# Four PSUM banks for the first gate and up tiles, silu written into the ring, and a shorter gap between the two score passes

## The chip, the cores and the metric

The kernel runs on one core of one Trainium2 chip. The metric is the device time of one launch in microseconds (us). It is written by hand: every engine has its own instruction stream, and all order between engines comes from semaphores.

## What is computed

Eight sequences (b = 0..7) pass through a block. A token mixer (attention-free: `exp(k)`, a 256 x 256 matrix of exponentials, a sigmoid gate) makes 256 image tokens of width 256; 128 text tokens are gathered from an embedding table, which gives T = 384 tokens. Then comes attention with 16 heads of width 16, relative positions in a window of 4 on either side, and last a mixture of 8 experts that are all computed, weighted by a router:

```
h = concat(layernorm(mixer(x)), W_E[x_txt] * 16)
h = h + attention(norm(h))            # scores = q k^T + band(q rel_k); softmax; p v + band(p) rel_v; Wo
w = routing_weights(norm(h))          # [T, 8]
out = h + sum_e w[:, e] * ((silu(x2 @ Wg[e]) * (x2 @ Wu[e])) @ Wd[e])     # x2 = norm(h), 256 hidden units each
```

## The kernel before, in words

**Tiles.** An expert has two tiles of 128 hidden units, so there are 16 tiles n = 0..15. For each, TensorE (PE) makes a gate tile and an up tile (`hidden_tile`): six matmuls each of 128 x 384, since activations and weights are split in a high and a low part. The gate tile goes to PSUM bank 6 (`G`), the up tile to bank 7 (`U`). ScalarE (ACT) writes silu of the gate to one buffer `silu`; VectorE (DVE) multiplies it by the up tile into a ring of six tiles (`hidden_tiles`, four in `hT` and two in `scratch`). `down` multiplies an expert's two ring tiles by its `w_d` for one of three token tiles i; `accumulate` on DVE adds the weighted result to `res`. Downs use banks 4 and 5 (`D`), but while the second score pass runs they use bank 7 ("spare").

**Order.** The experts of sequence b - 1 are spread as filling through the stages of sequence b. Every engine walks the same list, which `schedule` writes: the stages in turn, and between them filling from strings. In these `h` is a whole gate or up tile (two half tiles of three matmuls), `g` a half tile, and `p` one down for one token tile (two matmuls, recorded as four). A product (`hidden`) or `accumulate` is put on DVE's list before the next tile or down begins. `rounds` runs the list for b = 0 without experts, as a loop for b = 1..6, once more for b = 7, and then the experts of the last sequence by themselves. A period is one b with filling; there are seven.

**Stages of one period.** The mixer (bank 1 holds its sums, then `mix_out`); its norm (`mix_norm`, DVE and GpSimd (POOL)), with the router of b - 1 between; a second norm (`norm_stats`, `norm_scale`) and its transposes (`turn_norm`, L721); projections (`project_qk`, L814; `project_rel`, `project_v`); q and k are stacked by DMAs, and the relative scores go through DRAM and come back as a band that ACT and DVE copy (`L1095`, `L1321`). Then the **first score pass**: 24 items (`maxima`), each with four matmuls (L853, L858) and a row maximum on DVE (L1327) over two banks; items alternate over banks 0-1 and 2-3. After item 13 and after item 23 the maxima are turned and negated (`negate`: L721 into bank 5, ACT, DVE L1332, then DMAs). Then the **second score pass**: 24 items (`attend`), each two matmuls (L897), two band additions on DVE (L1348), an exponential on ACT (L1123); three pairs of banks rotate, the third pair is banks 4-5. `values` (L914) follows them. Then the output is turned (`turn_outputs`, L721; DVE L1356, L1358), the weights' band comes back through DRAM, and the output projection ends the attention (`residual`, L954).

**Waits that matter below.** Gate tile n waits for silu n - 1, up tile n for product n - 1. Silu n waits for product n - 1, since there is one `silu` buffer. Product n waits for the downs that free its ring slot. A first down of an expert waits for that expert's two products.

## Time and profile before

| | us |
|---|---|
| three timed runs | 1176.19, 1181.3 (median), 1184.11 |
| the profiled execution | 1182.4 |
| its span in the trace | 1179.7 |
| PE busy | 1001.1 (85%) |
| DVE busy | 745.0 (63%) |
| ACT busy | 516.6 (44%) |
| POOL busy | 262.4 (22%) |

The span is the time from the first to the last recorded instruction; 2.7 us lie around it. By the first matmul of the mixer (L741) the periods begin at 147.7, 285.7, 420.9, 558.0, 695.3, 830.8 and 967.8 us; the experts of the last sequence run alone from 1104.8 us. A group line gives the busy time, the mean of one instruction, and the idle time of the engine just ahead of it with what ended it.

### The profile page before, as it was taken

The page shows a single profiled execution, that of the slowest core. Times are in us where ns is not written, and L with a number is a line of the kernel's source. Part 1 is how long each engine was busy: PE and PEld are TensorE (multiplying, and loading weights), DVE is VectorE, ACT ScalarE, POOL GpSimd, SP SyncE. Part 2 cuts the span into 40 slices and gives each one's busy share as a digit, 9 for nine tenths or more (in the row PEclk, how much of TensorE's full clock was granted, in tenths as well). Part 3 has the DMA queues.
Part 4 walks back from the last instruction along what each step waited for, and adds up shares of the span by engine and source line. Part 5 has one row for each costly group of instructions (what it writes and reads, how often), then busy time and mean ns, then how long its engine had stood idle before and what let it go on. Part 6 is the DMA issues. An engine that isn't in the chain of part 4 may idle for free. (4 is left out here: it accounts for less than half of the span.)

```text
span 1179.7 us, 16827 instructions
## 1 busy us (share of the span) xinstructions
PE 1001.1 (85%) x5532; PEld 722.5 (61%) x5532; DVE 745.0 (63%) x1632; ACT 516.6 (44%) x836; POOL 262.4 (22%) x293
## 2 busy tenths in 40 slices
PE   4456689989898898989898898988889898988798
PEld 3221377637775577637776387746777377754687
DVE  5465366865578565883668655884658746785443
ACT  1264325662266523772256523664146622565210
POOL 1368131050211322040310402122210502113000
PEclk9778799999999999999999999999999999999799
DMA  7384205211070204202061101602042020702000
GB/s 149 96 208 143 43 5 131 58 32 29 7 161 19 41 20 108 61 19 56 5 156 31 38 23 38 131 19 41 19 109 61 21 53 5 169 2 43 14 1 14
DMA packets 100540, 70.16 MB, mean 59 GB/s; under 512 B 67659, under 2 KB 91723, under 8 KB 100331
## 3 DMA queue, kind: packets, MB, share of 16 engines
q1 hardware_dynamic: 99461, 68.43, 25.3%
q0 software_dynamic: 384, 1.05, 0.3%
q14 instruction: 39, 0.32, 0.1%
q8 instruction: 16, 0.26, 0.1%
q10 hardware_dynamic: 640, 0.10, 0.1%
HBM read 34.37 MB, written 16.31 MB: 43 GB/s over the span
## 5 line engine op out<-in xcount | busy, mean ns | idle before, releaser
L1609 POOL TENSOR_TENSOR bands<-scratch,one 64x432 f32<-64x432 f32 x128 | 119.2, 932 | 361.2 <-ACT scratch L1123 355.6
L1123 ACT ACTIVATE scratch<-S 128x768 f32<-128x768 f32 x192 | 154.8, 812 | 69.7 <-DVE S L1348 57.3
L1162 ACT ACTIVATE silu<-S 128x384 f32<-128x384 f32 x128 | 62.8, 491 | 278.9 <-PE S L983 185.7
L1327 DVE TENSOR_REDUCE maxima<-S 128x2 f32<-128x768 f32 x192 | 176.1, 951 | 10.1 <-PE S L858 7.9
L1348 DVE TENSOR_TENSOR S<-S,bands 64x144 f32<-64x144 f32 x384 | 154.7, 403 | 35.6 <-PE S L897 24.9
L1101 ACT ACTIVATE scratch<-scratch 32x240 bf16<-32x240 bf16 x224 | 145.2, 648 | 3.3
L1005 PE MATMUL S<-w_d,hT 128*128 128x256 f32 x576 | 136.4, 381 | 9.6 <-DVE res L1483 9.6
L853 PE MATMUL S<-k_st,q_st 128*128 128x384 bf16 x384 | 107.7, 336 | 29.2 <-ACT scratch L1095 11.5
L1005 PEld LDWEIGHTS S<-w_d,hT 128*128 128x128 f32 x576 | 107.2, 190 | 27.1 <-DVE res L1483 10.2
L897 PE MATMUL S<-q_st,k_st 128*128 128x384 bf16 x384 | 92.2, 335 | 21.8 <-ACT scratch L1123 20.5
L983 PE MATMUL S<-x_hi,wu_hi 128*128 128x384 f32 x256 | 77.5, 384 | 38.1 <-DVE hT L1471 33.8
L1483 DVE SCALAR_TENSOR_TENSOR res<-S,wgt,res 128x256 f32<-128x256 f32 x168 | 75.8, 480 | 49.1 <-PE S L1005 48.2
L1471 DVE TENSOR_TENSOR hT<-silu,S 128x384 f32<-128x384 f32 x96 | 52.9, 551 | 82.5 <-PE S L983 69.8
L914 PE MATMUL S<-scratch,v_one 128*17 128x384 f32 x768 | 83.9, 518 | 13.0 <-ACT scratch L1123 12.9
L897 PEld LDWEIGHTS S<-q_st,k_st 128*128 128x128 bf16 x384 | 26.9, 98 | 100.4 <-ACT scratch L1123 77.3
L858 PE MATMUL S<-scratch,ident_b 128*128 128x132 bf16 (+1 forms) x384 | 86.0, 224 | 0.0
L853 PEld LDWEIGHTS S<-k_st,q_st 128*128 128x128 bf16 x384 | 37.6, 98 | 77.9 <-issue 28.6
L983 PE MATMUL S<-x_lo,wg_hi 128*128 128x384 f32 x256 | 77.0, 361 | 0.0
L983 PE MATMUL S<-x_lo,wu_hi 128*128 128x384 f32 x256 | 75.9, 356 | 0.0
L983 PE MATMUL S<-x_hi,wg_hi 128*128 128x384 f32 x256 | 75.9, 379 | 0.0
L983 PEld LDWEIGHTS S<-x_hi,wu_hi 128*128 128x128 f32 x256 | 42.4, 194 | 50.5 <-DVE hT L1471 40.9
L1511 POOL TENSOR_TENSOR rstd<-mv,eps 128x3 f32<-128x3 f32 (+1 forms) x24 | 4.6, 193 | 290.7 <-DVE mv L1212 290.6
(185 smaller groups left out, 1659.3 us busy)
## 6 DMA issues: line engine op xcount, KB each, us to landing
bands<-d_band_s SPq DMA_DIRECT2D x16, 864.0 KB, 8.7
q_st<-scratch SPq DMA_DIRECT2D x48, 192.0 KB
k_st<-scratch SPq DMA_DIRECT2D x48, 192.0 KB, 3.1
d_band_w<-bands SPq DMA_DIRECT2D x32, 240.0 KB, 3.8
scratch<-d_band_t SPq DMA_DIRECT2D x32, 120.0 KB, 3.2
out<-scratch SPq DMA_DIRECT2D x8, 384.0 KB, 2.6
x_in<-in_x SPq DMA_DIRECT2D x8, 256.0 KB, 3.6
w_d<-in_L_ffn_Wg SPq DMA_DIRECT2D x2, 1024.0 KB, 8.9
```

The lines of the kernel that those rows point to most:

```text
L853: pe.matmul(S[:, bank, PAD:PAD + T], q_st[:, h, i * P:(i + 1) * P], k_st[:, h, :], start=True, stop=False, skip_group_check=True)
L858: mm = pe.matmul(S[:, bank, at + w0:at + w1], ident_b[:], band_h[:, i, h, w0:w1], start=False, stop=True, skip_group_check=True)
L897: mm = pe.matmul(S[:, 2 * (n % 3) + l, PAD:PAD + T], k_st[:, h, i * P:(i + 1) * P], q_st[:, h, :], start=True, stop=True)
L914: mm = pe.matmul(S[32 * l:32 * l + VC, 6, 0:T], v_one[:, i, h, :], p_t[:, h % PTS, i, :], start=(i == VALUE_TILES[0]), stop=(i == VALUE_TI ...
L983: mm = pe.matmul(dst[:, 0:T], ws[:, e, k, m * P:(m + 1) * P], xs[:, k, :], start=(j == 0), stop=(j == 3 * KT - 1), skip_group_check=True)
L1005: mm = pe.matmul(down_at(i, spare), hidden_tiles[(FT * e + m) % R_TILES][:, i * P:(i + 1) * P], w_d[:, e, m, :], start=(m == 0), stop=(m = ...
L1101: turned_band = nc.scalar.activation(spread_band(c, heads), loaded_band(c, heads), ACT.Copy)
L1123: nc.scalar.activation(dst, S[:, c0:c0 + 2, PAD:PAD + T], ACT.Exp).then_inc(exp_done.sem, 1)
L1327: dve.tensor_reduce(dst, S[:, c0:c0 + 2, PAD:PAD + T], AX, ALU.max).then_inc(max_done.sem, 1)
L1348: dve.tensor_tensor(win, win, band, ALU.add).then_inc(sc_add.sem, 1)
L1483: dve.scalar_tensor_tensor((out_st if last else res)[:, i], down_at(i, spare), wgt[:, i, e:e + 1], res[:, i], ALU.mult, ALU.add).then_inc( ...
L1609: nc.gpsimd.tensor_tensor(bands[rows, :, :, 2 * pair:2 * pair + 2].rearrange("p i w h -> p h i w"), win, one[rows].unsqueeze(2).unsqueeze( ...
```

## The change

It has four parts. (1) Gate and up tiles 1, 3 and 5 go to banks 4 and 5, the others stay in banks 6 and 7. Up to tile 6 a gate or up tile therefore waits for the silu or product of the tile two before it, not one; tile 1 waits for the router's exponential, which is what read bank 5 last. The first down of expert 0 waits for six products where it waited for two. (2) Silu is written straight into the ring slot, and DVE multiplies in place; the wait for a free slot moves from DVE to ACT, and silu no longer waits for the product before it. (3) The strings move filling: one down more ahead of the first pass, four downs and 22 half tiles in the first pass (before, three and 20), none between the passes (before, one tile and three downs), the second pass has its six downs behind items 1, 3, 6, 11, 17 and 23 (before 2, 4, 6, 11, 17 and 23), the last of them ahead of `values`, and one down more follows behind the second pass. (4) At b = 0 POOL fills `k_st` and `q_st` before it waits for the gathered text rows, not after.

```diff
@@ -88,16 +88,17 @@
 FILL_MIX = [("residual", ""), ("mix_in", ""), ("turn_x2", ""), ("mix_sums", ""), ("router", "h"),
             ("mix_out", ""), ("router_zone", "h"), ("mix_norm", "h"), ("router_rank", "hh"),
             ("norm_stats", "h"), ("norm_scale", ""), ("rank_sum", "hhh"), ("turn_norm", "h"), ("router_pick", ""),
-            ("project_qk", ""), ("project_rel", "h"), ("project_v", "hppphppp")]
-FILL_MAXIMA = "." + 6 * "g" + "ppp" + 14 * "g"
+            ("project_qk", ""), ("project_rel", "h"), ("project_v", "hppphpppp")]
+FILL_MAXIMA = 6 * "g" + "pppp" + 12 * "g" + "hh"
 WEIGHTS_MAXIMA, WEIGHTS_ATTEND = (10, 18), (2, 12)
 VALUE_TILES = (2, 0, 1)
-FILL_NEGATE = "hppp"
-FILL_ATTEND = {2: "p", 4: "p", 6: "p", 11: "p", 17: "p", 23: "p"}
-FILL_OUT = [("turn_outputs", "hhh"), ("turn_attn", "hhhhhpp"), ("turn_weights", "ppp"), ("rel_values", "p")]
+FILL_NEGATE = ""
+FILL_ATTEND = {1: "p", 3: "p", 6: "p", 11: "p", 17: "p", 23: "p"}
+FILL_OUT = [("turn_outputs", "hhh"), ("turn_attn", "hhhhhppp"), ("turn_weights", "ppp"), ("rel_values", "p")]
 FILL_ROUTER = "hhh"
 FILL_REST = 9 * "h" + 5 * "ppphhhh" + "ppp" + "ppp" + "ppp"
 R_TILES = 6
+OTHER_BANKS = (1, 3, 5)
 R_DIST = 4
 ZONE_LO = float(np.float32(0.5 - np.log(4.0 / 3.0)))
 ZONE_HI = 0.5
@@ -181,7 +182,6 @@
         x2_hi = sb("x2_hi", [P, KT, T], F32R)
         x2_lo = sb("x2_lo", [P, KT, T], F32R)
         wgt = sb("wgt", [P, TT, NE])
-        silu = sb("silu", [P, T])
         hT = sb("hT", [P, 4, T])
         stat = sb("stat", [P, TT, 6])
         mv = sb("mv", [P, TT, 2])
@@ -363,13 +363,13 @@
                 name, t, half = halves.pop(0)
                 if half == 0:
                     flush()
+                assert t < R_TILES or seen["down"] >= 2 * ((t - R_TILES) // FT + 1)
                 held = 0
                 if name == "up" and half == 0 and state["spare"] and not state["in_attend"]:
                     held, state["spare"] = state["spare"], 0
                 steps.append((name, t, half, held))
                 if name == "up" and half:
                     seen["up"] += 1
-                    assert t < R_TILES or seen["down"] >= 2 * ((t - R_TILES) // FT + 1)
                     late.append(("hidden", t))
             def down_tile():
@@ -442,13 +442,15 @@
                 if n == ITEMS - 1:
+                    fill(FILL_ATTEND.get(n, ""))
                     steps.append(("values", AH // GRP - 1, VALUE_TILES[0], dict(at_start)))
                 g, at = divmod(n - 7, 6)
                 if g >= 0 and at < TT:
                     steps.append(("values", g, VALUE_TILES[at], dict(at_start)))
                 if n >= 9 and (n - 9) % 6 == 0:
                     steps.append(("copy", (n - 9) // 6))
-                fill(FILL_ATTEND.get(n, ""))
+                if n < ITEMS - 1:
+                    fill(FILL_ATTEND.get(n, ""))
                 if not ffn and n in WEIGHTS_ATTEND:
                     steps.append(("more_weights", len(WEIGHTS_MAXIMA) + WEIGHTS_ATTEND.index(n)))
             if not ffn:
@@ -499,6 +501,17 @@
         def spread_band(c, heads):
             return band_h[c * BR:(c + 1) * BR, :, heads, c * BR:c * BR + WR]
+
+        def gate_bank(n):
+
+            return S[:, 4] if n in OTHER_BANKS else G
+
+        def up_bank(n):
+            return S[:, 5] if n in OTHER_BANKS else U
+
+        def before_in_bank(n):
+
+            return n - 1 if n <= max(OTHER_BANKS) + 1 else n
         def down_at(i, spare):
@@ -975,8 +988,10 @@
             def hidden_tile(f, n, half, dst, hi, lo, done, free):
                 e, m = n // FT, n % FT
-                if n and half == 0:
-                    pe.wait_ge(free.sem, free.at(f, n))
+                if before_in_bank(n) > 0 and half == 0:
+                    pe.wait_ge(free.sem, free.at(f, before_in_bank(n)))
+                elif n == OTHER_BANKS[0] and half == 0:
+                    pe.wait_ge(r_act.sem, r_act.at(f, 1))
                 terms = [(ws, xs, k) for ws, xs in ((hi, x2_hi), (hi, x2_lo), (lo, x2_hi)) for k in range(KT)]
                 for j in range(3 * half, 3 * half + 3):
                     ws, xs, k = terms[j]
@@ -986,17 +1001,17 @@
                     mm.then_inc(done.sem, 1)
             def gate(f, n, half, held):
-                hidden_tile(f, n, half, G, wg_hi, wg_lo, gate_pe, silu_done)
+                hidden_tile(f, n, half, gate_bank(n), wg_hi, wg_lo, gate_pe, silu_done)
             def up(f, n, half, held):
                 if held:
                     pe.wait_ge(acc_done.sem, acc_done.at(f, acc_of(held)))
-                hidden_tile(f, n, half, U, wu_hi, wu_lo, up_pe, h_done)
+                hidden_tile(f, n, half, up_bank(n), wu_hi, wu_lo, up_pe, h_done)
             def down(f, e, i, spare, ups):
                 part = i // 2
                 if i == 0 or spare:
-                    pe.wait_ge(h_done.sem, h_done.at(f, ups if spare else FT * (e + 1)))
+                    pe.wait_ge(h_done.sem, h_done.at(f, ups if spare else max(FT * (e + 1), max(OTHER_BANKS) + 1)))
                 if i == 0 and e == 0:
                     pe.wait_ge(r_act.sem, r_act.at(f, 1))
                 if e and i != 1:
@@ -1157,9 +1172,10 @@
                 if half == 0:
                     return
                 act.wait_ge(gate_pe.sem, gate_pe.at(f, n + 1))
-                if n:
-                    act.wait_ge(h_done.sem, h_done.at(f, n))
-                nc.scalar.activation(silu[:], G[:, 0:T], ACT.Silu).then_inc(silu_done.sem, 1)
+                if n >= R_TILES:
+                    act.wait_ge(down_pe.sem, down_pe.at(f, 2 * ((n - R_TILES) // FT + 1)))
+                nc.scalar.activation(hidden_tiles[n % R_TILES], gate_bank(n)[:, 0:T], ACT.Silu
+                                     ).then_inc(silu_done.sem, 1)
             rounds(act, {"mix_in": mix_in, "prepare": prepare, "turn_norm": turn_norm,
                          "project_qk": project_qk, "project_rel": project_rel, "maxima": maxima,
@@ -1466,9 +1482,8 @@
             def hidden(f, n):
                 dve.wait_ge(silu_done.sem, silu_done.at(f, n + 1))
                 dve.wait_ge(up_pe.sem, up_pe.at(f, n + 1))
-                if n >= R_TILES:
-                    dve.wait_ge(down_pe.sem, down_pe.at(f, 2 * ((n - R_TILES) // FT + 1)))
-                dve.tensor_tensor(hidden_tiles[n % R_TILES], silu[:], U[:, 0:T], ALU.mult).then_inc(h_done.sem, 1)
+                tile = hidden_tiles[n % R_TILES]
+                dve.tensor_tensor(tile, tile, up_bank(n)[:, 0:T], ALU.mult).then_inc(h_done.sem, 1)
             def accumulate(f, e, part, spare):
                 dve.wait_ge(down_pe.sem, down_pe.at(f, 2 * e + part + 1))
@@ -1527,18 +1542,19 @@
             def mix_sums(b):
+                if not later(b):
+
+                    ones = float(np.frombuffer(np.uint32(0x3F803F80).tobytes(), np.float32)[0])
+                    for st, value in ((k_st, ones), (q_st, 0.0)):
+                        nc.gpsimd.memset(st[:].rearrange("p h t -> p (h t)").bitcast(F32), value
+                                         ).then_inc(pool_consts, 1)
+                    pool.wait_ge(pool_consts, 7 + len(NEVER_WRITTEN))
+
                 pool.wait_ge(txt_loaded.sem, txt_loaded.at(b, 1))
                 if later(b):
                     pool.wait_ge(res_ready.sem, res_ready.at(b - 1, TT))
                 nc.gpsimd.tensor_tensor(hid[:, IT], txt_row[:], root_e[:].broadcast_to([P, E]), ALU.mult
                                         ).then_inc(hid_ready.sem, 1)
-                if not later(b):
-
-                    ones = float(np.frombuffer(np.uint32(0x3F803F80).tobytes(), np.float32)[0])
-                    for st, value in ((k_st, ones), (q_st, 0.0)):
-                        nc.gpsimd.memset(st[:].rearrange("p h t -> p (h t)").bitcast(F32), value
-                                         ).then_inc(pool_consts, 1)
-                    pool.wait_ge(pool_consts, 7 + len(NEVER_WRITTEN))
             def mix_out(b):
                 root(b, mix_dve, 8 + 2 * IT, mix_root, IT)
```

PE's order ahead of the first score pass, in the loop (L1005 and L1020 are downs, L983 and L998 gate or up tiles, L853 and L866 the first item's matmul; `[waits ...]` names semaphores). Before:

```order
L983 MATMUL S<-x_hi,wu_lo 128x384 x2
L1001 REGISTER_ALU [waits h_done]
L1005 MATMUL S<-w_d,hT 128x256 [waits r_act]
L1005 MATMUL S<-w_d,hT 128x256 x5
...
L1003 REGISTER_ALU
L1005 MATMUL S<-w_d,hT 128x256 [waits acc_done]
L1005 MATMUL S<-w_d,hT 128x256
L841 ISA
```

After:

```order
L998 MATMUL S<-x_hi,wu_lo 128x384 x2
L1014 REGISTER_ALU
L1020 MATMUL S<-w_d,hT 128x256 [waits r_act,h_done]
L1020 MATMUL S<-w_d,hT 128x256 x5
...
L1018 REGISTER_ALU
L1020 MATMUL S<-w_d,hT 128x256 [waits acc_done]
L1020 MATMUL S<-w_d,hT 128x256
L1018 REGISTER_ALU [waits h_done]
L1020 MATMUL S<-w_d,scratch 128x256 [waits acc_done]
L1020 MATMUL S<-w_d,scratch 128x256
L854 ISA
```

The seventh down (it reads ring tiles in `scratch`) now stands ahead of the first item and waits for an accumulation; the first down's `h_done` is now a count of six.

PE's order between the two passes, in the loop (L721 and L734 turn the maxima, L897 and L910 are the second pass). Before:

```order
L721 MATMUL S<-ident,maxima 8x128 [waits neg_dve]
L721 MATMUL S<-ident,maxima 8x128 x2
L983 MATMUL S<-x_hi,wu_hi 128x384 [waits h_done]
L983 MATMUL S<-x_hi,wu_hi 128x384
L983 MATMUL S<-x_lo,wu_hi 128x384 x2
L983 MATMUL S<-x_hi,wu_lo 128x384 x2
L1003 REGISTER_ALU [waits h_done]
L1005 MATMUL S<-w_d,hT 128x256 [waits acc_done]
L1005 MATMUL S<-w_d,hT 128x256 x3
L1005 MATMUL S<-w_d,hT 128x256 [waits acc_done,neg_dve]
L1005 MATMUL S<-w_d,hT 128x256
L886 ISA
```

After:

```order
L734 MATMUL S<-ident,maxima 8x128 [waits neg_dve]
L734 MATMUL S<-ident,maxima 8x128 x2
L899 ISA
L910 MATMUL S<-q_st,k_st 128x384 [waits max_done,neg_in0]
L910 MATMUL S<-q_st,k_st 128x384 x3
L1014 REGISTER_ALU
L1020 MATMUL S<-w_d,hT 128x256 [waits acc_done,h_done]
L1020 MATMUL S<-w_d,hT 128x256
L910 MATMUL S<-q_st,k_st 128x384 [waits acc_done,neg_dve]
L910 MATMUL S<-q_st,k_st 128x384
```

The up tile and the three downs are gone from between the turned maxima and the second pass, and one down stands between its second and third item.

## Rows read from the trace of the kernel before

**Rows 1.** The page: busy time of PE, and the granted clock in 40 slices.
```profile
PE 1001.1 (85%) x5532; PEld 722.5 (61%) x5532; DVE 745.0 (63%) x1632; ACT 516.6 (44%) x836; POOL 262.4 (22%) x293
PEclk9778799999999999999999999999999999999799
```

**Rows 2.** Windows: length, busy us and count by engine, clock, DMA share, GB/s.
```profile
core 0: us, PE busy (x) PEld busy (x) DVE busy (x) ACT busy (x) POOL busy (x), PEclk, DMA share, GB/s
420.70:557.80 137.10, 123.07 (x692) 89.22 (x691) 91.16 (x201) 64.64 (x104) 27.90 (x34) 0.98 0.24 53
695.10:830.50 135.40, 121.24 (x692) 88.46 (x691) 91.40 (x201) 64.38 (x104) 27.94 (x34) 0.99 0.24 54
472.00:499.90 27.90, 26.39 (x171) 18.71 (x171) 26.05 (x34) 20.92 (x34) 0.00 (x0) 1.00 0.31 64
504.60:530.70 26.10, 21.52 (x146) 7.93 (x144) 21.61 (x54) 20.15 (x27) 13.03 (x14) 1.00 0.09 20
```

**Rows 3.** Timeline, mixer's norm to projection: start, us, instruction, [idle before <- what ended it].
```profile
440.18 0.62 PE L983 MATMUL S<-x_hi,wu_hi 128*128 128x384 f32 x2 [1.60 <-DVE hT L1471]
...
445.37 1.06 DVE L1218 TENSOR_SCALAR scratch<-hid,mv,rstd 128x256 f32<-128x256 f32 x3 [1.25 <-POOL rstd L1514]
...
447.27 0.55 DVE L1471 TENSOR_TENSOR hT<-silu,S 128x384 f32<-128x384 f32 x1 [0.19 <-DVE scratch L1445]
...
447.88 0.62 PE L983 MATMUL S<-x_hi,wu_hi 128*128 128x384 f32 x2 [2.67 <-DVE hT L1471]
...
449.69 0.84 PE L983 MATMUL S<-x_lo,wg_hi 128*128 128x384 f32 x2
...
450.97 1.48 PE L721 MATMUL S<-ident,scratch 128*128 128x128 f32 x6
...
453.38 2.74 PE L814 MATMUL S<-scratch,w_q 128*128 128x384 f32 x8
```

**Rows 4.** Timeline, first downs to the first item of the first pass.
```profile
464.71 2.75 PE L1005 MATMUL S<-w_d,hT 128*128 128x256 f32 x12
...
464.98 0.56 DVE L1471 TENSOR_TENSOR scratch<-silu,S 128x384 f32<-128x384 f32 x1 [0.66 <-PE S L983]
...
470.28 0.88 DVE L1483 SCALAR_TENSOR_TENSOR res<-S,wgt,res 128x256 f32<-128x256 f32 x2 [2.30 <-PE S L1005]
...
471.07 0.88 DVE L1321 COPY scratch<-scratch 32x240 bf16<-32x240 bf16 x2
...
472.01 0.34 PE L853 MATMUL S<-k_st,q_st 128*128 128x384 bf16 x1 [0.90 <-DVE scratch L1321]
```

**Rows 5.** Timeline, last maxima to the second pass.
```profile
498.03 1.82 DVE L1327 TENSOR_REDUCE maxima<-S 128x2 f32<-128x768 f32 x2
...
499.98 0.49 PE L721 MATMUL S<-ident,maxima 128*8 128x128 f32 x3 [0.68 <-DVE maxima L1327]
...
501.10 0.55 DVE L1332 SCALAR_TENSOR_TENSOR neg_max<-S,neg_max 8x384 bf16<-8x384 f32 x1 [1.25 <-ACT neg_max L1110]
...
504.67 5.16 DVE L1348 TENSOR_TENSOR S<-S,bands 64x144 f32<-64x144 f32 x12
```

**Rows 6.** Timeline, end of the second pass, in the periods from 420.9 and 695.3.
```profile
532.87 2.19 PE L914 MATMUL S<-scratch,v_one 128*17 128x384 f32 x16
...
535.13 0.49 ACT L1127 ACTIVATE o_sb<-S 128x384 f32<-128x384 f32 x1 [4.45 <-PE S L914]
...
807.88 0.49 ACT L1127 ACTIVATE o_sb<-S 128x384 f32<-128x384 f32 x1 [2.81 <-PE S L914]
```

**Rows 7.** Timeline, sequence 0: statistics, the second memset, the root.
```profile
29.85 0.15 DVE L1212 BATCH_NORM_AGGREGATE mv<-stat 128x2 f32<-128x6 f32 x1
30.69 2.65 POOL L1539 MEMSET q_st<- 128x3072 f32 x1
33.42 0.19 POOL L1511 TENSOR_TENSOR rstd<-mv,eps 128x2 f32<-128x2 f32 x1
```

**Rows 8.** Timeline, the last experts alone: up tile 2 and gate tile 5.
```profile
1125.84 0.62 PE L983 MATMUL S<-x_hi,wu_hi 128*128 128x384 f32 x2 [2.03 <-DVE hT L1471]
...
1131.22 0.52 PE L983 MATMUL S<-x_hi,wg_hi 128*128 128x384 f32 x2
```

More of the change, by code:

```diff
@@ L1528, in mix_sums @@
             def mix_sums(b):
-                pool.wait_ge(txt_loaded.sem, txt_loaded.at(b, 1))
-                if later(b):
-                    pool.wait_ge(res_ready.sem, res_ready.at(b - 1, TT))
-                nc.gpsimd.tensor_tensor(hid[:, IT], txt_row[:], root_e[:].broadcast_to([P, E]), ALU.mult
-                                        ).then_inc(hid_ready.sem, 1)
                 if not later(b):
@@ L1541, in mix_sums @@
                     pool.wait_ge(pool_consts, 7 + len(NEVER_WRITTEN))
+                pool.wait_ge(txt_loaded.sem, txt_loaded.at(b, 1))
+                if later(b):
+                    pool.wait_ge(res_ready.sem, res_ready.at(b - 1, TT))
+                nc.gpsimd.tensor_tensor(hid[:, IT], txt_row[:], root_e[:].broadcast_to([P, E]), ALU.mult
+                                        ).then_inc(hid_ready.sem, 1)
             def mix_out(b):
```

## The prediction

> **What bounds the kernel now.** I read the page first: PE is busy 85% of the span, and its granted clock is at nine tenths or more in nearly all slices behind the first four or five [rows 1]. So PE's stream sets the time, and what can be won is its idle time and what stands in line with it. Next come the windows of one period [rows 2]: 135.4 to 137.1 us long, PE busy 121 to 123, DVE 91, ACT 65, POOL 28. The last two windows are the score passes. In the first, 27.9 us, DVE is busy 26.05 us and the weight loads of PE only 18.71: there DVE sets the pace. In the second, 26.1 us, PE, DVE and ACT are each busy 20 to 22 us, and the chain matmul, addition, exponential turns through all three. Then the timeline, where each stage's entry is read: what ends the wait ahead of the mixer's norm [rows 3], ahead of the first pass [rows 4], ahead of the second [rows 5] and behind it [rows 6].
>
> Between the mixer and the projections PE waits for products on DVE: 1.60 us ahead of up tile 1 and 2.67 us ahead of up tile 3 [rows 3]. The latter product could not run sooner, as it stands on DVE's list behind the second norm and two router steps. After that wait two tiles run slow: three matmul pairs need 0.84 us each where a pair elsewhere takes 0.52 [rows 3, 8], which is the lower clock of 1.2 instead of 2.4 GHz. The transposes of the norm start at 450.97, although their input is there at 445.37 + 1.06 = 446.43.
>
> **The change, term by term, for one period.** Prices: a gate or up tile (1131.22 - 1125.84) / 5 = 1.08 us [rows 8]; a down of one token tile 2.75 / 3 = 0.9, an accumulation 0.88 / 2 = 0.44 [rows 4].
>
> *Tiles over four banks, silu in the ring.* Up tile 1 no longer waits, so PE goes on at 440.18 - 1.60 = 438.6. Up tile 3 now needs product 1, not product 2. Six tiles are to come before the transposes: 6 x 1.08 = 6.5, which ends at 445.1, before 446.43. So the transposes start at 446.43, 4.5 us earlier, and are bound by the norm's own chain (DVE, POOL, DVE), none of whose links waits for a tile. Up tile 4 then waits for product 2, done at 447.27 + 0.55 = 447.82; one tile later, at 448.9, the projections begin, against 453.38: **-4.5**. PE is late here no more; the norm is. Of this about 1.3 us is the slow clock; if the shorter idle time (about 1.3 + 0.7 us) still brings the lower clock, only 3.2 remain.
>
> *Six products ahead of the first down.* Product 5 ends at 464.98 + 0.56 = 465.54, the down now starts at 464.71 [rows 4]: +0.83. All downs ahead of the first pass move back with it. The seventh down (0.9) fits into PE's 0.90 us wait, but another accumulation now stands ahead of DVE's two band copies, which already follow the accumulations without a gap and release the first item: +0.44. Together **+1.3**. Everything between the projections and here is a chain of ACT, DVE and DMAs that starts with the projections, so the 4.5 us are carried over.
>
> *First pass.* One accumulation more on DVE, the bound engine: +0.4 at least. On PE half tiles worth one tile (1.08) and one down (0.9) come in; if none of it found a gap, and no more than that, +1.9. PE has room of some microseconds in the window's weight loads, but the last two items carry a whole tile each and PE can be only two items ahead. I take the middle, **+1.1**.
>
> *Between the passes.* PE issues one tile and three downs there, and DVE's additions start at 504.67, behind three accumulations. The last maximum ends at 498.03 + 1.82 = 499.85, the negated maxima at 501.10 + 0.55 = 501.65 [rows 5]. The last product (0.55) fits into the 1.25 us that DVE waits for ACT there. So the additions can start at 501.65: **-3.0**. What is late next is the negation itself, not the matmuls, since the first item's need only the last maximum. The DMAs that carry the second half of the negated maxima are needed at item 12 alone, half a pass later; their cover stays.
>
> *Second pass.* Four accumulations instead of five on DVE: **-0.4**. A down still waits once for the accumulation just issued (now the one behind item 3, before the one behind item 6): nothing. Its end: from the last exponential to the copy of the last values 4.45 us pass in one period and 2.81 in another [rows 6], where the downs between the values run at the higher clock. By the periods' lengths (five of seven are near 137, two near 135.3) the slow case is the common one. Now the down is issued ahead of the values, in time that PE waits for the exponential. What remains is the last 16 value matmuls, 2.19 us with part of them slow. The gain lies between 1.0 (fast period, down taken out) and 2.8 (slow case gone too): I take **-1.6**, nearer the low end since the idle time ahead of the values shrinks but does not vanish.
>
> *Behind the second pass.* Two accumulations instead of one ahead of up tile 12: +0.4; one down more: +0.9. PE runs without gaps there, so **+1.3**.
>
> Sum: -4.5 + 1.3 + 1.1 - 3.0 - 0.4 - 1.6 + 1.3 = -5.8 us a period, times seven: -40.6.
>
> *Once.* At b = 0 the root waits for the second memset: 33.42 instead of 29.85 + 0.15 = 30.0 [rows 7], on the only chain that runs: **-3.4**; at worst a DMA holds the chain later on and it is 0. With the last sequence alone, up tile 2 no longer waits 2.03 us [rows 8], and the first down waits 0.83 us as above: **-1.2**.
>
> Total -45.2. From the profiled execution's own 1182.4 us: **1137 us** (span 1134.5). The median of the runs shown, 1181.3, is 1.1 lower and the runs spread over 8 us, so this is about 1136 to 1137 against it.
>
> **Against the Trainium skill.** The rows show the clock fall once behind the 2.67 us wait, and in slow periods at the end of the second pass. "TensorE: Matmul & The Clock Gate", section "A second HAM failure mode: psum-queue depth-cycling", tells of a kernel that cycles through PSUM banks, idles briefly between groups, and loses throughput to a clock that goes up and down. This change cycles through more banks. By the trace the waits are for a product, and more banks take them away; by the page the rule would speak for the third rival below.
>
> **Rivals.**
> 1. *The passes swallow part of it* (0.20). For it: the first pass is 93% full on DVE and gets more work on PE too, and its two whole tiles stand at the very end. Then the pass costs 1.9, the negation is as much as 1.3 later, and the end of the second pass gives 1.0: -5.8 + 0.8 + 1.3 + 0.6 = -3.1 a period, -21.7 - 4.6: 1156. Against it: the room in the weight loads of PE [rows 2].
> 2. *The change does not do what it says at the norm* (0.06): the product two tiles back is late as well, since DVE's list is unchanged, or a DMA holds the first pass where it is. Then the 4.5 us are lost: -1.3 a period, -9.1 - 4.6: 1169. Against it: the late product of [rows 3] is number 2, and up tile 3 stops waiting for it.
> 3. *Slower: the lower clock stays* (0.04). A tile then needs three pairs at 0.64 a pair (449.69 to 450.33), 1.9 us: 0.84 more. Of 32 tiles in a period seven more at this rate undo the gain; with ten, 8.4 - 5.8 = +2.6 a period, +18 - 4.6: 1196. For it: short waits remain at the transposes (1.3) and at up tile 4. Against it: a wait of 1.60 us [rows 3] was followed by no slow matmul, and the change makes PE's waits fewer and shorter.
>
> The forecast itself has 0.70. **Range:** with the ends of the open terms (-4.5 to -3.2, +0.4 to +1.9, -2.8 to -1.0) the sum goes from -7.7 to -3.1 a period, 1124 to 1156; rival 1 lies at its upper end. So 1124 to 1157; rivals 2 and 3 and the tails are the fifth left out. One per cent is 11.8 us, about what a measurement can tell from no change. Faster by more: 0.93; within: 0.05 (most of that from rival 2, a bit from 3); slower: 0.02.
>
> **What would show it.** A period of 130 to 131 us. In it: transposes right behind the norm's scaling, with a PE wait of 1 to 2 us ahead of them on DVE's L1218; no wait near 2.7 us for a product; a wait of some 0.8 us for the sixth product ahead of the first down; from the projections to the first item 20 instead of 18.6 us; the first addition 1.8 us behind the last maximum instead of 4.8; the copy of the last values about 2 us behind the last exponential. The forecast is wrong if the transposes do not start right behind the scaling, if the first pass grows by over 2 us, or if tiles run at 0.64 a pair for longer stretches than now.

## The result and the profile after

The changed kernel takes **1128.8 us** (median of four runs, 1128.56 to 1129.27) against 1178.7 for the kernel before on the same chip (1173.8 to 1184.11): ratio 0.958, interval 0.953 to 0.962. The profiled execution took 1128.56 us, its span 1126.6, which is 53.1 less than before. The forecast was 1137, so the gain came out some 8 us larger, inside the range.

The page of the changed kernel, the rows that answer to [rows 1]:

```profile
PE 982.5 (87%) x5532; PEld 710.5 (63%) x5532; DVE 744.7 (66%) x1632; ACT 515.8 (46%) x836; POOL 262.9 (23%) x293
PEclk9687899999999999999999999999999999999899
```

The same 5532 matmuls keep PE busy 18.6 us less: their number is unchanged, and the mean granted clock over the span is 0.97 where it was 0.95. Windows of the changed kernel, in the order of [rows 2]: the period from 404.5, its first pass, its second pass:

```profile
404.50:534.30 129.80, 119.66 (x693) 87.20 (x691) 91.31 (x202) 64.33 (x104) 28.00 (x34) 1.00 0.25 56
452.80:481.40 28.60, 27.92 (x181) 20.47 (x181) 26.46 (x35) 19.37 (x32) 0.00 (x0) 1.00 0.30 63
483.20:508.70 25.50, 21.68 (x150) 8.06 (x152) 21.09 (x52) 20.71 (x28) 13.08 (x14) 1.00 0.09 22
```

A period is 129.8 us instead of 135.4 to 137.1, at a granted clock of 1.00 where [rows 2] have 0.98 and 0.99. The timeline from the mixer's norm to the projections (as [rows 3]; start, us, instruction, idle before):

```profile
426.49 0.62 PE L998 MATMUL S<-x_hi,wu_hi 128*128 128x384 f32 x2
...
429.03 1.06 DVE L1234 TENSOR_SCALAR scratch<-hid,mv,rstd 128x256 f32<-128x256 f32 x3 [1.25 <-POOL rstd L1529]
...
430.14 0.87 PE L734 MATMUL S<-ident,scratch 128*128 128x128 f32 x6 [1.27 <-DVE scratch L1234]
430.93 1.02 DVE L1486 TENSOR_TENSOR hT<-hT,S 128x384 f32<-128x384 f32 x2 [0.19 <-DVE scratch L1461]
...
431.54 0.62 PE L998 MATMUL S<-x_hi,wu_hi 128*128 128x384 f32 x2 [0.52 <-DVE hT L1486]
...
432.70 1.77 PE L827 MATMUL S<-scratch,w_q 128*128 128x384 f32 x5
```

Up tile 3 (426.49) waits no more. The transposes wait 1.27 us for the norm's scaling (429.03 + 1.06 = 430.09) and begin right behind it; up tile 4 waits 0.52 us for product 2; the projections begin at 432.70. From the entry of the first pass:

```profile
444.30 0.55 DVE L1486 TENSOR_TENSOR scratch<-scratch,S 128x384 f32<-128x384 f32 x1 [0.66 <-PE S L998]
...
444.91 2.86 PE L1020 MATMUL S<-w_d,hT 128*128 128x256 f32 x12 [0.71 <-DVE scratch L1486]
...
450.57 1.35 DVE L1498 SCALAR_TENSOR_TENSOR res<-S,wgt,res 128x256 f32<-128x256 f32 x3 [2.28 <-PE S L1020]
...
451.84 0.88 DVE L1337 COPY scratch<-scratch 32x240 bf16<-32x240 bf16 x2
...
452.78 0.34 PE L866 MATMUL S<-k_st,q_st 128*128 128x384 bf16 x1
```

The first down waits 0.71 us for the sixth product, and three accumulations instead of two stand ahead of the band copies [rows 4]. Between the passes (as [rows 5]) and at the end of the second (as [rows 6]):

```profile
480.36 0.96 DVE L1343 TENSOR_REDUCE maxima<-S 128x2 f32<-128x768 f32 x1 [0.32 <-PE S L871]
...
482.57 0.55 DVE L1348 SCALAR_TENSOR_TENSOR neg_max<-S,neg_max 8x384 bf16<-8x384 f32 x1 [0.47 <-ACT neg_max L1125]
483.15 2.53 DVE L1364 TENSOR_TENSOR S<-S,bands 64x144 f32<-64x144 f32 x6
...
484.87 0.50 PE L910 MATMUL S<-q_st,k_st 128*128 128x384 bf16 x2 [1.09 <-ACT scratch L1138]
486.25 1.13 PE L1020 MATMUL S<-w_d,hT 128*128 128x256 f32 x4 [0.88 <-DVE res L1498]
...
506.91 1.65 ACT L1138 ACTIVATE scratch<-S 128x768 f32<-128x768 f32 x2
...
510.17 0.49 ACT L1142 ACTIVATE o_sb<-S 128x384 f32<-128x384 f32 x1 [1.60 <-PE S L927]
```

The additions follow the negated maxima at 483.15, which is 1.83 us behind the last maximum (481.32). The last exponential ends at 508.56, and the copy of the last values follows 1.61 us later.

**The stages of a period.** Each border between two stages is one row of the timeline: the period's start (first matmul of the mixer), the first projection, the first item, the end of the last maximum, the first addition of the second pass, the end of the last exponential, the copy of the last values, the next period's start. The period from 420.9 before [rows 3 to 6] and the one from 404.6 after:

| stage, us | before | after | difference | forecast |
|---|---|---|---|---|
| start to projections | 32.4 | 28.1 | -4.3 | -4.5 |
| to the first item | 18.6 | 20.1 | +1.5 | +1.3 |
| to the last maximum | 27.8 | 28.5 | +0.7 | +1.1 |
| to the first addition | 4.8 | 1.8 | -3.0 | -3.0 |
| to the last exponential | 26.0 | 25.4 | -0.6 | -0.4 |
| to the copy | 4.45 (two periods 2.8) | 1.6 | -2.8 or -1.2, mean -2.3 | -1.6 |
| to the next period | 22.9 | 24.1 | +1.3 | +1.3 |

Before the differences are rounded they add up to -6.8 a period. One period of seven in the changed kernel, the first, does not look like this: it takes 131.4 us, with 28.7 and 21.2 in the first two stages, at a lower clock in both. The whole span adds up by period starts: the first period starts 4.2 us earlier (143.5 for 147.7), the six from there to the seventh take 780.1 for 820.1 us (-40.0), and from its start to the end of the span 203.0 for 211.9 (-8.9): -53.1.

### The profile page after: what moved, and what is told of

The parts are those of the page before. It is cut to its first block, busy times and chain, and to the rows that moved or that the text cites. A ratio compares the mean times of both kernels' runs of the same rounds, so it can differ in the third digit from the quotient of the medians.

```text
span 1126.6 us, 16799 instructions
## 1 busy us (share of the span) xinstructions
PE 982.5 (87%) x5532; PEld 710.5 (63%) x5532; DVE 744.7 (66%) x1632; ACT 515.8 (46%) x836; POOL 262.9 (23%) x293
## 4 chain that ended last, share of the span: by engine, by line
PE 44%; issue 24%; DVE 17%; ACT 6%; POOL 4%; DMA 3%; SPq 1%; POOLq 0%; DVEq 0%; ACTq 0%
PE S L998 13%; PE S L1020 8%; DVE S L1364 6%; PE S L866 5%; PE S L827 4%; PE S L927 3%; PE S L910 3%; ACT scratch L1138 2%; DVE res L1498 2%; PE S L846 2%; ACT scratch L1116 2%; DMA txt_row<-in_L_txt_W_E,txt_idx 2%; DVE maxima L1343 2%; PE S L871 1%; POOL rstd L1529 1%
## 5 line engine op out<-in xcount | busy, mean ns | idle before, releaser
L1020 PE MATMUL S<-w_d,hT 128*128 128x256 f32 x576 | 140.3, 383 | 12.4 <-DVE res L1498 6.7
L1177 ACT ACTIVATE hT<-S 128x384 f32<-128x384 f32 x96 | 47.1, 491 | 207.0 <-PE S L998 206.7
L1020 PEld LDWEIGHTS S<-w_d,hT 128*128 128x128 f32 x576 | 105.6, 190 | 33.5 <-DVE scratch L1486 8.3
L866 PE MATMUL S<-k_st,q_st 128*128 128x384 bf16 x384 | 108.1, 335 | 20.5 <-DVE maxima L1343 10.2
L910 PE MATMUL S<-q_st,k_st 128*128 128x384 bf16 x384 | 91.8, 338 | 25.3 <-ACT scratch L1138 24.2
L1486 DVE TENSOR_TENSOR hT<-hT,S 128x384 f32<-128x384 f32 x96 | 52.2, 551 | 66.7 <-PE S L998 64.1
L910 PEld LDWEIGHTS S<-q_st,k_st 128*128 128x128 bf16 x384 | 27.5, 98 | 102.0 <-ACT scratch L1138 69.4
L927 PE MATMUL S<-scratch,v_one 128*17 128x384 f32 x768 | 79.7, 497 | 6.4 <-ACT scratch L1138 6.3
L998 PE MATMUL S<-x_hi,wu_hi 128*128 128x384 f32 x256 | 75.3, 375 | 11.0 <-DVE res L1498 7.0
L866 PEld LDWEIGHTS S<-k_st,q_st 128*128 128x128 bf16 x384 | 37.6, 98 | 66.0 <-issue 29.1
L998 PE MATMUL S<-x_lo,wu_hi 128*128 128x384 f32 x256 | 75.0, 352 | 0.0
L998 PE MATMUL S<-x_hi,wg_hi 128*128 128x384 f32 x256 | 73.7, 369 | 0.0
L998 PE MATMUL S<-x_lo,wg_hi 128*128 128x384 f32 x256 | 73.1, 349 | 0.0
L998 PE MATMUL S<-x_hi,wu_lo 128*128 128x384 f32 x256 | 66.3, 340 | 0.0
```

The costliest lines, as they stand in the source:

```text
L866: pe.matmul(S[:, bank, PAD:PAD + T], q_st[:, h, i * P:(i + 1) * P], k_st[:, h, :], start=True, stop=False, skip_group_check=True)
L910: mm = pe.matmul(S[:, 2 * (n % 3) + l, PAD:PAD + T], k_st[:, h, i * P:(i + 1) * P], q_st[:, h, :], start=True, stop=True)
L927: mm = pe.matmul(S[32 * l:32 * l + VC, 6, 0:T], v_one[:, i, h, :], p_t[:, h % PTS, i, :], start=(i == VALUE_TILES[0]), stop=(i == VALUE_TI ...
L998: mm = pe.matmul(dst[:, 0:T], ws[:, e, k, m * P:(m + 1) * P], xs[:, k, :], start=(j == 0), stop=(j == 3 * KT - 1), skip_group_check=True)
L1020: mm = pe.matmul(down_at(i, spare), hidden_tiles[(FT * e + m) % R_TILES][:, i * P:(i + 1) * P], w_d[:, e, m, :], start=(m == 0), stop=(m = ...
```

## The experiments

**Three parts of the change, each alone.** The banks and the ring without the strings: `FILL_MIX`'s last string, `FILL_MAXIMA`, `FILL_NEGATE`, `FILL_ATTEND`, `FILL_OUT`, the place of the fill ahead of `values`, and POOL's memsets as before. In the cuts of the edits `...` stands for lines left out.

```diff
...
-FILL_MAXIMA = 6 * "g" + "pppp" + 12 * "g" + "hh"
+FILL_MAXIMA = "." + 6 * "g" + "ppp" + 14 * "g"
...
-FILL_NEGATE = ""
+FILL_NEGATE = "hppp"
...
```

> Only the tiles over four banks and silu in the ring; filling strings and the memsets as before. Theory (the parts act where the prediction put them and add up): mixer to projections 28.1 us instead of 32.45, projections to first item about 19.5 instead of 18.7 (the sixth product only), first pass, gap between the passes (4.8) and what follows unchanged: -3.5 us a period, -1.3 with the last sequence, about 1153 us for 1179. Rival (the parts work only together, since the two passes take back what comes earlier): the first pass grows by the 3 to 4 us and the time stays within 0.5% of before.

Measured: 1154.9 us, ratio 0.978 (0.976 to 0.981). Stages, in the order of the table: 28.1 to 29.1, then 19.6 in the two periods without a low clock at the norm and 20.2 to 20.9 in the other five, and from the first item on as before (27.9, 4.8, 26.0, 2.8, 22.9). So the sixth product ahead of the first down costs 19.6 - 18.6 = 1.0, and the seventh down the other 0.5. The end of the second pass is 2.8 in all seven periods, although nothing was edited there: it lost its low clock. At the norm the waits are those of the change, and yet in five periods the matmuls behind them are slow, as here in the fourth:

```profile
571.63 0.87 PE L732 MATMUL S<-ident,scratch 128*128 128x128 f32 x6 [1.29 <-DVE scratch L1232]
573.03 0.80 PE L996 MATMUL S<-x_hi,wu_hi 128*128 128x384 f32 x2 [0.53 <-DVE hT L1484]
573.63 0.84 PE L996 MATMUL S<-x_lo,wu_hi 128*128 128x384 f32 x2
```

The strings and the place of the fill without banks, ring and memsets:

> Only the new filling strings and the last down of the second pass ahead of the values; banks, silu buffer and memsets as before. Theory: mixer to projections stays at 32.4, its slow clock too; first pass +0.7, last maximum to first addition 1.8 instead of 4.8, end of the second pass to the copy 1.6 to 2.6 instead of 2.8 to 4.4, behind it +0.9 to 1.3: -3.0 to -3.5 us a period, about 1156 us. Rival (the moved filling is only paid elsewhere, and the gain is all in the banks): no change.

Measured: 1156.2 us, 0.980 (0.978 to 0.983). Stages: 30.9 (five periods) or 32.4 (two), 19.1, 28.5, 1.8, 26.2 to 26.7, 1.6, 24.1. Two of these are not what the edit does by itself: the norm's 30.9, where nothing was edited, and the second pass, which is longer than the 26.0 before although it has one accumulation less. A window of that pass shows a clock of 0.94:

```profile
361.40:388.10 26.70, 22.99 (x146) 8.89 (x144) 21.16 (x52) 20.74 (x28) 13.07 (x14) 0.94 0.07 21
```

The memset block alone:

> Only POOL's two memsets ahead of its wait for the text rows at sequence 0. Theory: the root of sequence 0 at about 30 instead of 33.4 us and everything behind it 3.4 to 3.7 us earlier, periods unchanged: 0.3% faster. Rival (a DMA or the weights hold sequence 0 later on): the root is earlier, the start of sequence 1 is not, no change.

Measured: 1176.6 us, 0.9975 (0.9957 to 0.9993), half a per cent at most. Its trace shows the root of sequence 0 no longer held up [rows 7]:

```profile
29.51 0.20 POOL L1511 TENSOR_TENSOR rstd<-mv,eps 128x2 f32<-128x2 f32 x1 [1.70 <-DVE mv L1212]
```

The part of sequence 0 is 130.0 us for 133.5 here, but this part differs between traces: 132.0 to 133.5 in the four kernels with the memsets as before, 129.3 to 132.7 in the ten with them moved. Up to the first projection the two groups stay apart, 31.1 to 31.9 against 28.0 to 29.5.

The three parts give -2.2, -2.0 and -0.25 per cent, -4.4 together, against -4.2 for the whole, so the totals add up within the intervals. The stages do not: each part alone has low stretches of the clock in other places than the whole, and both parts alone lose the 1.6 us at the end of the second pass. That the sums agree is in part chance.

**Banks against ring.** The changed kernel with all tiles in banks 6 and 7, silu still in the ring:

```diff
-OTHER_BANKS = (1, 3, 5)
+OTHER_BANKS = ()
...
```

The lines left out set the waits back to one tile and to two products.

> The changed kernel with all gate and up tiles in banks 6 and 7 again (waits for the silu or product one tile back, first down for two products); silu in the ring, strings and memsets stay. Theory (the banks carry the 4.3 us at the norm, the ring alone nothing, as PE waits for a product): mixer to projections 30.9 to 32.4 us, projections to first item 19.1, the rest as in the changed kernel: about 1152 us, 2% slower than the changed one. Rival (the freed silu buffer carries it): mixer to projections below 30 us, time within 0.5% of 1129.

Measured: 1153.5 us, 0.976 (0.972 to 0.981), which is where the strings and the memsets alone stand (-2.0 and -0.25 per cent). Its timeline, up tile 3 and the transposes:

```profile
439.94 0.62 PE L996 MATMUL S<-x_hi,wu_hi 128*128 128x384 f32 x2 [2.67 <-DVE hT L1484]
...
442.15 0.82 PE L734 MATMUL S<-ident,scratch 128*128 128x128 f32 x6
```

The old wait of 2.67 us is back in full, and the stages are those of the strings alone (30.9 or 32.4, 19.1, 28.5). So the ring without the banks is worth nothing here, and the gain at the norm needs the banks. Whether the banks would give it without the ring, with the one `silu` buffer, was not run.

**How much of it is the clock?** The kernel before, with 14 short matmuls into the free bank 4 ahead of up tile 3's wait, whose results nobody reads:

```diff
+                if n == 3 and half == 0:
+                    for _ in range(14):
+                        pe.matmul(S[:, 4, 0:2 * F + E], ident_b[:], bias_b[:], start=True, stop=True)
```

> The kernel before, with 14 matmuls of 128 x 384 in bf16 into bank 4, which nobody reads, ahead of up tile 3's wait for its product; they fill its 2.7 us of idle time. Theory (1.3 us of the 4.5 won at the norm is the lower clock behind that wait): no stretch at 1.2 GHz there, up tile 3 starts at the same place, the projections 1.0 to 1.4 us earlier, about 8 us (0.7%) faster in all. Rival (the clock costs nothing, the wait is all): projections at the same place or later by what the extra matmuls overrun, no change or slower.

Measured: 1169.4 us, 0.991 (0.989 to 0.993). Its timeline at the place of [rows 3]:

```profile
439.75 1.30 PE L994 MATMUL S<-bias_b,ident_b 128*128 128x384 bf16 x7
...
441.43 0.62 PE L983 MATMUL S<-x_hi,wu_hi 128*128 128x384 f32 x2 [0.38 <-DVE hT L1474]
...
443.65 0.82 PE L721 MATMUL S<-ident,scratch 128*128 128x128 f32 x6
...
445.35 2.74 PE L814 MATMUL S<-scratch,w_q 128*128 128x384 f32 x8
```

Up tile 3 still runs only when its product is there, but the transposes now take 0.82 instead of 1.48 us, and the stage is 30.9 instead of 32.4. Of the 4.3 us at the norm, 1.5 is thus the clock and 2.8 the wait. The kernel before gained 0.9% by added work alone; the medians are 11.3 us apart, and this stage in seven periods gives 7 x 1.5 = 10.5 of it.

**The last down's place.** The changed kernel with the down of item 23 behind the values again:

```diff
                 if n == ITEMS - 1:
-                    fill(FILL_ATTEND.get(n, ""))
...
-                if n < ITEMS - 1:
-                    fill(FILL_ATTEND.get(n, ""))
+                fill(FILL_ATTEND.get(n, ""))
```

> The changed kernel with the last down of the second pass behind the first value matmuls again. Theory (the down's place gives 1.0 us, and the lower clock behind the idle time there gave the rest of the 2.3): last exponential to copy 2.8 instead of 1.6 in periods at the high clock, 4.4 where it falls, +1.2 to +2.8 a period, 1137 to 1148 us. Rival (the place of the down means nothing, only the clock): 1.6 us stays where the clock stays high, 1129 us.

Measured: 1140.2 us, 0.966 (0.962 to 0.970), 11.3 above the change. Its timeline at the end of the second pass:

```profile
378.60 0.84 PE L925 MATMUL S<-scratch,v_one 128*17 128x384 f32 x8 [1.56 <-ACT scratch L1136]
379.37 1.13 PE L1018 MATMUL S<-w_d,scratch 128*128 128x256 f32 x4
380.43 1.49 PE L925 MATMUL S<-scratch,v_one 128*17 128x384 f32 x16
...
381.99 0.49 ACT L1140 ACTIVATE o_sb<-S 128x384 f32<-128x384 f32 x1 [2.68 <-PE S L925]
```

The copy comes 2.6 to 2.7 us behind the exponential, 1.1 more than in the change, in every period: 7.6 us. This is what the down's place costs at the high clock. Of the rest, 1.0 us lies ahead of the first period, and most of the other 2.7 us is a lower clock at the norm or in the second pass, in three of the periods where the change has it in one.

**Can the entry be had back?** Two bank tiles instead of three, so that the first down waits for four products:

```diff
-OTHER_BANKS = (1, 3, 5)
+OTHER_BANKS = (1, 3)
```

> The changed kernel with only tiles 1 and 3 in banks 4 and 5; tile 5 is back in banks 6 and 7, so the first down waits for four products, which are long there. Theory (0.8 us of the 1.35 lost between projections and first item is the wait for the sixth product): projections to first item 19.3 instead of 20.1, mixer to projections unchanged at 28.1, -0.8 a period, about 1123 us. Rival (up tile 5 now waits for product 4 behind DVE's splitting of k, or the DMA chain sets the first item): 20.1 stays, no change.

Measured: 1129.1 us, 0.955 (0.951 to 0.959), no difference from the change. The entry is 19.1 instead of 20.1 as the sixth product's price says. But windows of its second pass in two successive periods read:

```profile
355.60:381.00 25.40, 22.25 (x147) 9.13 (x147) 21.33 (x52) 20.02 (x27) 12.41 (x14) 1.00 0.09 22
484.50:511.00 26.50, 23.79 (x147) 10.15 (x147) 21.58 (x53) 20.38 (x28) 12.69 (x14) 0.94 0.09 21
```

In six of seven periods the pass is 0.9 to 1.2 longer than 25.4, at a mean clock of 0.93 or 0.94. The timeline of the same kernel at the start of both passes:

```profile
359.14 0.50 PE L910 MATMUL S<-q_st,k_st 128*128 128x384 bf16 x2 [1.09 <-ACT scratch L1138]
360.53 1.13 PE L1020 MATMUL S<-w_d,hT 128*128 128x256 f32 x4 [0.89 <-DVE res L1498]
361.50 1.24 PE L910 MATMUL S<-q_st,k_st 128*128 128x384 bf16 x6
...
487.92 0.50 PE L910 MATMUL S<-q_st,k_st 128*128 128x384 bf16 x2 [1.09 <-ACT scratch L1138]
489.31 1.48 PE L1020 MATMUL S<-w_d,hT 128*128 128x256 f32 x4 [0.89 <-DVE res L1498]
490.58 2.13 PE L910 MATMUL S<-q_st,k_st 128*128 128x384 bf16 x6
```

The two waits are the same to 0.01 us, and in the change as well (1.09 and 0.88). Behind them six score matmuls take 1.24 us in one period and 2.13 in the next. The 0.97 won at the entry is lost again to the clock.

The other half of the entry: the seventh down moved from ahead of the first pass into it (`FILL_MIX`'s last string back to `"hppphppp"`, and `FILL_MAXIMA` now `"p" + 6 * "g" + "pppp" + 10 * "g" + "hhh"`).

> The changed kernel with the seventh down behind the first item of the first pass (strings hppphppp, and p, 6 g, 4 p, 10 g, 3 h). Theory (the accumulation ahead of the band copies costs 0.4): projections to first item 19.7, first pass longer by 0.4 on DVE or by up to 0.9 on PE: 1126 to 1133 us. Rival (the accumulation is not on the path): 20.1 stays and the first pass grows: 1131 to 1136 us.

Measured: 1131.2 us, 0.957 (0.953 to 0.962): 0.47 less at the entry (19.6), 0.4 more in the pass (28.9). Both are the size of one accumulation (0.44), not of a down (0.9), so that down costs one accumulation on DVE wherever it stands. The median is 2.4 us above the change's all the same; in the trace sequence 0 takes 3.1 us longer than in the change's, and periods 2 to 6 take the same.

**Following the clock.** Two bank tiles, and six short matmuls in the wait ahead of the fourth item (`S[:, 6, ...]`, written as in the kernel before with 14 of them), whose results nobody reads:

> Tiles 1 and 3 alone in banks 4 and 5, and six matmuls of 128 x 384 in bf16 into bank 6, which nobody reads, ahead of the fourth item of the second pass, where PE has 1.1 us of idle time. Theory (the 1.0 us that the first pass's entry gained was lost again to the lower clock in the second pass, 26.35 instead of 25.43 us, by chance of when its idle times fall): no low stretch there, second pass 25.4 in every period, entry stays 19.1, period 128.8, about 1123 us. Rival (the second pass is longer because it starts closer to something else, a DMA or POOL): 26.35 stays, 1129 us.

Measured: 1127.6 us, 0.953 (0.951 to 0.956). The second pass is 25.4 in all periods, as meant, but windows of two periods show that the low clock moved to the norm of every other one:

```profile
404.30:534.70 130.40, 121.93 (x698) 88.92 (x697) 91.33 (x201) 64.51 (x104) 28.05 (x34) 0.99 0.25 56
534.70:663.40 128.70, 120.28 (x698) 87.80 (x697) 91.27 (x201) 64.48 (x104) 28.04 (x34) 1.00 0.25 57
```

Then the second down of the pass one item later, behind the accumulation that it waits for (0.88 us in the change), with nothing added: once with two bank tiles, once with the change's three.

```diff
-FILL_ATTEND = {1: "p", 3: "p", 6: "p", 11: "p", 17: "p", 23: "p"}
+FILL_ATTEND = {1: "p", 4: "p", 6: "p", 11: "p", 17: "p", 23: "p"}
```

> Tiles 1 and 3 alone in banks 4 and 5, and the second down of the second pass behind item 4 instead of item 3, without extra matmuls. Theory (the down behind item 3 waits 0.9 us for the accumulation just issued; behind item 4 it does not, so PE's idle time at the pass's start is only the 1.1 us): second pass 24.6 to 25.4, low stretches there fewer, 1119 to 1124 us. Rival (the idle time only moves to the next matmul, and the clock still falls): 26.3 in most periods, 1129 us.

> The changed kernel with the second down of the second pass behind item 4 instead of item 3. Theory: second pass up to 0.8 shorter than 25.43, 1123 to 1128 us. Rival: no change in the pass (25.4), or the period's new length lets the clock fall somewhere, 1129 to 1136 us.

Measured: 1126.0 (0.9525, interval 0.950 to 0.955) and 1128.3 us (0.954, 0.952 to 0.956). The pass falls to 24.8 in both, so that wait was worth 0.6. Yet with two tiles six of seven periods have the low clock at the norm, 28.5 and 20.3 where the one period without it has 28.1 and 19.1, and with three tiles three of seven have it (28.7 to 28.9 and 20.9 to 21.3) where the change has one. What is won in the pass is lost at the next norm.

**All idle places filled.** Two bank tiles, the down behind item 4, and short unread matmuls in three waits: seven ahead of the transposes, three ahead of up tile 4 (bank 2), six ahead of the fourth item (bank 6).

```diff
...
+            def keep_busy(n):
+                for _ in range(n):
+                    pe.matmul(S[:, 2, 0:2 * F + E], ident_b[:], bias_b[:], start=True, stop=True)
...
```

> Tiles 1 and 3 alone in banks 4 and 5, the second down of the second pass behind item 4, and matmuls of 128 x 384 in bf16, whose results nobody reads, in three idle places of PE: seven ahead of the norm's transposes (1.27 us idle), three ahead of up tile 4 (0.53), six ahead of the second pass's fourth item (1.1). Theory (the lower clock that now falls at the transposes in most periods and costs 1.7 us is all that keeps this version at 1126): periods of 128.1 us with 28.1, 19.1, 28.5, 1.8, 24.8, 1.6 and 24.1, no low stretch in the loop, about 1115 us. Rival (the clock falls in another place then, or the extra matmuls cost what they save): 1124 to 1130 us.

Measured: **1115.9 us** (1112.8 to 1120.5), 0.946 (0.943 to 0.949), 1.1% below the change and the fastest of all. Its timeline at the norm:

```profile
427.00 1.31 PE L816 MATMUL S<-bias_b,ident_b 128*128 128x384 bf16 x7
428.44 0.88 PE L734 MATMUL S<-ident,scratch 128*128 128x128 f32 x6
429.16 0.65 PE L816 MATMUL S<-bias_b,ident_b 128*128 128x384 bf16 x3
429.84 0.62 PE L1007 MATMUL S<-x_hi,wu_hi 128*128 128x384 f32 x2
...
431.01 2.42 PE L833 MATMUL S<-scratch,w_q 128*128 128x384 f32 x7
```

No wait shows there, and the stage is as long as in the change's (431.01 - 402.9 = 28.1): the added matmuls cost the stage nothing. A window of the kernel with two tiles and the down behind item 4, around its transposes:

```profile
428.00:436.00 8.00, 7.30 (x24) 4.95 (x25) 3.49 (x16) 2.26 (x5) 1.86 (x1) 0.79 0.00 0
```

and the same window, then the whole period, of the kernel with the waits filled:

```profile
428.00:436.00 8.00, 7.83 (x33) 5.08 (x32) 4.48 (x18) 3.34 (x6) 1.87 (x1) 1.00 0.00 0
402.90:531.10 128.20, 122.04 (x709) 88.77 (x708) 91.45 (x201) 64.45 (x104) 28.04 (x34) 1.00 0.25 57
```

Every period is now 128.1 to 128.3 us, 1.5 less than the 129.7 without the added matmuls, at a clock of 1.00. From the first period's start to the end of the span it is 969.6 us instead of 979.0; the medians are 10.1 apart, 0.9%, and the ratios to the kernel before 0.7% (0.9525 and 0.946). Which of the three places is needed was not taken apart.

## Why the prediction was right, and where a step was not

- **The norm, -4.5: measured -4.3.** The transposes start behind the scaling, and the waits are 1.27 and 0.52 us where 1.3 and 0.7 were worked out. The prediction put about 1.3 of it down to the clock; the added matmuls in the kernel before give 1.5. That the ring alone does not do it is shown by the kernel with all tiles in banks 6 and 7. One thing in this term was in part luck: it took the clock to stay high behind the shorter waits, on the ground that no slow matmul follows the wait of 1.60 us. In the change it did so in six periods of seven, but with the banks and the ring alone, behind the same waits (1.29 and 0.53 us), in only two.
- **The entry, +1.3: measured +1.5.** Its parts were written as 0.83 and 0.44; measured they are 1.0 (products) and 0.5 (the seventh down).
- **The first pass, +1.1: measured +0.7.** The middle between 0.4 and 1.9 was too careful. The one accumulation more on DVE explains 0.44 of it, so PE found room for most of a tile and a down. Rival 1 needed 1.9 here and falls with it.
- **Between the passes, -3.0, and behind the second, +1.3: measured the same.**
- **The end of the second pass, -1.6: measured -1.2 or -2.8, mean -2.3.** This is the term that was mis-sized, and with the first pass it makes most of the 8 us. The prediction named both cases, said that the slow one is the common one, and yet took a value near the fast end, on the ground that some idle time remains there. Five periods at -2.8 and two at -1.2 give the mean. The kernel with the down put back has 2.7 where the change has 1.6, so the down's place gives 1.1. The other 1.6 of the slow periods is the low clock leaving this stage, and that is not the down's doing: it left also in the kernel with the banks and the ring alone, where the down stands as before (2.8 in all periods).
- **Once, -3.4 and -1.2: measured about -3.9 and -1.6**, the latter from 98.0 to 97.6 us behind the last copy with +1.3 of the pass's tail in it. The root is released as worked out (29.51 us in the kernel with the memsets alone, 33.42 before), but the length of sequence 0 differs by up to 3.4 us between traces with the memsets at the same place, so the half microsecond over the forecast says nothing.

Rival 2 would have lost the 4.3 us; the norm takes 28.1 us for 32.4. Rival 3, the clock, had a real mechanism and the wrong sign for this change: the granted clock rose, from 0.95 to 0.97 over the span. The rule named with it (the Trainium skill, "TensorE: Matmul & The Clock Gate", section "A second HAM failure mode: psum-queue depth-cycling") ties an up-and-down clock to cycling through PSUM banks with short idle times between the groups of matmuls. The going up and down is in these traces, and no kernel here with more banks has more low stretches than its partner with fewer: with three tiles in the other banks one of seven periods has a stretch at the low clock; with the ring alone, which uses two banks for them, all seven have one.

What the forecast did not see is that the terms are not independent: the clock's share of one stage can be lost in another, as the kernels with two bank tiles show. Here that worked in the change's favour. Why three bank tiles with that order keep the clock high in six periods stays open; two bank tiles, one down moved by one item, or the old strings each have more low stretches in their traces.

## What to carry to other kernels

When a wait on an accumulator's reader stands in PE's stream, look for which product or copy is late, and count how many banks would put it one step further back: here three tiles in two more banks took a wait worth 2.8 us a period off and put 1.0 us on at the first down into those banks, while silu in the ring by itself took off nothing. Price work that stands behind the last step of a pass (a down behind the last exponential) as wholly on the path, and put it ahead of that step's wait. Once such edits stop paying although a stage gets shorter, compare the granted clock by stage; filling short waits of PE with unread matmuls gave 0.7 to 0.9% here, and 0.9% in the kernel before.

## What was unexpected of the hardware

- **Equal waits, unequal clocks.** Idle times of 1.09 and 0.89 us at the start of the second pass are followed by the high clock in one period and by the lower in the next, in one program. The earlier wait of 2.67 us at the norm is followed by both as well: in the kernel with the ring alone the transposes behind it take 0.82 us in the period shown, where [rows 3] have 1.48. So in these traces the idle time alone does not tell what the stretch behind it costs.
- **A low stretch has a price by its place.** At the start of the second pass it costs 0.9 to 1.2 us (26.3 to 26.7 for 25.4), at the norm of the late versions 1.6 (0.4 of it to the projections, 1.2 to the first item), at the end of the second pass before the change 1.6 (4.45 for 2.81).
- **It moves.** Taking idle time out of the second pass put the low clock at the norm (clock 0.79 in the window around the transposes); it vanished from the loop only in the kernel with three waits filled, one in the second pass and two at the norm.
